# A four-layer graph attention kernel: another order of the work on three engines while the adjacency loads

**Profiler page.** One profiled execution on the slowest core, in us unless ns is written; L12 is line 12 of the kernel. 1 busy time (PEld: TensorE's weight loads), 2 busy tenths in 40 slices (PEclk: granted clock), 3 DMA queues, 4 the chain that ended last, 5 costly groups with the idle time before them and its releaser, 6 DMA issues.

```text
span 596.0 us, 7873 instructions
## 1 busy us (share of the span) xinstructions
PE 539.8 (91%) x3308; PEld 208.2 (35%) x3308; DVE 363.3 (61%) x539; ACT 260.2 (44%) x281; POOL 31.5 (5%) x31
## 2 busy tenths in 40 slices
PE   7579997998998998997988998996889999999997
PEld 6322222342232343323243223353244444433332
DVE  3888789448989548989547989547948500110000
ACT  3387964525665425665524665441144653000000
POOL 2400000211000110000100000022000000000000
PEclk9997999999999999999989999998579999999999
DMA  8977000000000000000000000000000000000000
GB/s 310 404 254 249 21 1 0 1 2 1 1 0 1 2 1 1 1 1 0 1 1 2 0 2 1 0 1 1 1 0 1 1 1 1 0 1 0 1 11 26
DMA packets 5634, 19.42 MB, mean 33 GB/s; under 512 B 608, under 2 KB 608, under 8 KB 5600
## 3 DMA queue, kind: packets, MB, share of 16 engines
q1 hardware_dynamic: 5600, 18.93, 8.7%
HBM read 18.40 MB, written 0.52 MB: 32 GB/s over the span
## 4 chain that ended last, share of the span: by engine, by line
PE 66%; DVE 21%; ACT 7%; issue 4%; POOL 1%; DMA 0%; DVEq 0%; ACTq 0%
PE PROD L766 11%; PE X L1025 9%; DVE X L1307 9%; PE PROD L1025 9%; PE X L758 7%; PE S L786 6%; ACT big L457 4%; PE X L1016 2%; PE X L1012 2%; DVE tops L1576 2%; DVE big L1319 2%; ACT big L503 1%; PE M L621 1%; PE M L720 1%; DVE big L1316 1%
## 5 line engine op out<-in xcount | busy, mean ns | idle before, releaser
L457 ACT ACTIVATE big<-X,v 128x1024 f32<-128x1024 f32 x128 | 141.6, 1113 | 104.5 <-PE X L758 104.1
L1307 DVE SCALAR_TENSOR_TENSOR X<-wB,v,aB 128x1024 f32<-128x1024 f32 x128 | 163.0, 1290 | 28.5 <-ACT big L457 27.1
L766 PE MATMUL PROD<-big,Wh 128*64 128x512 f32 x512 | 135.9, 612 | 1.5 <-ACT big L457 1.3
L758 PE MATMUL X<-nadj,bigI 128*64 128x512 bf16 x512 | 79.0, 388 | 22.0 <-DVE X L1307 21.7
L758 PEld LDWEIGHTS X<-nadj,bigI 128*64 128x64 bf16 x512 | 25.8, 110 | 105.6 <-DVE X L1307 72.1
L786 PE MATMUL S<-big,onesf 128*32 128x512 f32 x400 | 53.3, 604 | 2.4 <-DVE big L1319 2.4
L766 PEld LDWEIGHTS PROD<-big,Wh 128*64 128x64 f32 x512 | 31.6, 137 | 52.3 <-issue 29.8
L1025 PE MATMUL PROD<-big,Wh 128*64 128x512 f32 x128 | 30.6, 594 | 0.0
L390 POOL TENSOR_TENSOR rr<-var,mhalf 128x8 f32<-128x8 f32 x8 | 14.5, 1817 | 302.8 <-DVE var L1168 302.8
L1025 PE MATMUL PROD<-nadj,Wh 128*64 128x512 f32 x128 | 30.0, 593 | 0.0
L1025 PE MATMUL X<-big,Wh 128*64 128x512 f32 x128 | 28.6, 594 | 0.0
(11 more groups left out here) (290 smaller groups left out, 567.5 us busy)
## 6 DMA issues: line engine op xcount, KB each, us to landing
big<-in_adjT SPq DMA_DIRECT2D x28, 512.0 KB, 6.7
aB<-in_adjT SPq DMA_DIRECT2D x4, 512.0 KB, 6.6
cst<-in_cst SPq DMA_DIRECT2D x1, 537.0 KB, 8.0
x<-in_xT SPq DMA_DIRECT2D x1, 512.0 KB, 3.8
out<-x SPq DMA_DIRECT2D x2, 256.0 KB, 2.0
late<-in_late SPq DMA_DIRECT2D x1, 272.5 KB, 5.7
cst<-in_cst SPq DMA_DIRECT2D x1, 263.0 KB, 2.7
```

Of the source, the lines that this page charges most:

```text
L457: act.activation(prob[:, t % U, :], X[t % 2][:], ACT.Exp, bias=v2[l % 2][:, k:k + 1]).then_inc(p_ready, 1)
L758: last = pe.matmul(X[t % 2][feat(side), hh * BANK:(hh + 1) * BANK], bigI[:, feat(side)], nadj[:, k, half_cols(c, hh)], start=False, stop=T ...
L766: last = pe.matmul(PROD[c][feat(hh), :], Wh[l % 2][:, k, :], prob[:, t % U, hh * BANK:(hh + 1) * BANK], start=k == 0, stop=k == NB - 1)
L1307: dve.scalar_tensor_tensor(X[t % 2][:], wB[:, cols(c)], v8[l % 2][:, k:k + 1], aB[:, cols(c)], ALU.max, ALU.add).then_inc(x_written, 1)
```

**Timings so far.**

| what | before |
| --- | --- |
| median of 3 runs | 594.77 us (593.6 to 595.09) |
| profiled execution, its own time | 597.78 us |
| span of that execution | 596.0 us |
| PE (TensorE) busy | 539.8 us, 91% |
| DVE (VectorE) busy | 363.3 us, 61% |
| ACT (ScalarE) busy | 260.2 us, 44% |
| mean granted TensorE clock | 0.966 |

**Computes.**

```python
def gat(h, adj, W, a_src, a_dst):           # one attention layer
    Wh = h @ W
    e = (Wh @ a_src)[:, None] + (Wh @ a_dst)[None, :]
    e = jax.nn.leaky_relu(e, 0.2)
    att = softmax(where(adj > 0, e, -9e15), axis=1)
    return elu(att @ Wh)

h = maximum(layernorm(x), 0); x = x + gat(h, adj, ...)          # layer l = 0
h = maximum(layernorm(x), 0); x = x + gat(h, adj, ...)          # layer l = 1
h = maximum(layernorm(x), 0); x = x + two_gat_layers_and_mlp(h) # layers l = 2, 3
h = maximum(layernorm(x), 0)
k, q = normalised(h) @ w_k, normalised(h) @ w_q
a = adj * softmax(k @ q.T / sqrt(8)); a = a / a.sum(-1)
x = x + (a + a @ a / 2 + (a @ a) @ (a @ a) / 6) @ normalised(h)
```

**Modification.** ScalarE makes the 8-bit copies of pieces 4 and 5 before the source row of the first half and no longer between the two halves' rows. The second half's row and its broadcast move from ahead of the remaining 8-bit copies to behind the shift rows of layer 0; TensorE's instructions for them move with them. VectorE takes piece 1 behind the second clip, piece 4 ahead of the first features, and pieces 6 and 7 behind the second half's features. TensorE gets 23 more `repeat` products in three places of the load phase and one place just ahead of the loop (6, 3, 10 and 4).

```diff
@@ ScalarE
             adjacency8(1)
             adjacency8(2)
+            adjacency8(4)
+            adjacency8(5)
             w_row(0)
             w_broadcast(0)
-            adjacency8(4)
-            adjacency8(5)
-            w_row(1)
-            w_broadcast(1)
             for n in range(7, NB):
                 if not by_dve(n):
                     adjacency8(n)
@@
                 shift_rows(l, 0, 4 if l else 2)
+                w_row(2 * l + 1)
                 if l == 0:
                     adjacency8(NB + 2)
+                    w_broadcast(1)
                     adjacency8(NB + 3)
-                if l:
-                    w_row(2 * l + 1)
@@ TensorE
             for n in range(NCH):
                 features(n)
-            for n in range(NCH):
-                w_rows(n)
-                w_broadcast(n)
+            pe.wait_ge(adj_ready, 1)
+            repeat(X[1][:, BANK:CH], 6)
+            w_rows(0)
+            repeat(X[1][:, BANK:CH], 3)
+            w_broadcast(0)
+            repeat(X[1][:, BANK:CH], 10)
 
             for l in range(GAT):
                 top_levels(l)
-                if l:
-                    w_rows(2 * l + 1)
+                w_rows(2 * l + 1)
                 repeat(M, 17 if l else 8)
                 if l == 0:
                     chunk_levels(1, 0)
                     chunk_levels(1, 1)
+                    w_broadcast(1)
+                    repeat(PROD[0], 4)
@@ VectorE
             convert(0)
             clip(0)
-            convert(1)
             variance(0)
             clip(1)
+            convert(1)
             convert(2)
@@
             variance(1)
             convert(3)
             weight_norms()
-            for n in range(NCH):
-                features(n)
-                for i in range(2):
-                    feature_rows(n, i)
-                convert(4 + 2 * n)
-                convert(5 + 2 * n)
-                row_parts(n)
+            convert(4)
+            features(0)
+            for i in range(2):
+                feature_rows(0, i)
+            convert(5)
+            row_parts(0)
+            features(1)
+            for i in range(2):
+                feature_rows(1, i)
+            convert(6)
+            convert(7)
+            row_parts(1)
             convert(8)
             value_bounds()
```

**Estimate beforehand.** The prediction took ScalarE to bound the load phase before and VectorE after the change. Its sum was 594.8 - 1.9 (earlier clamp) - 0.9 (clock) = 592.0 us, range 590.3 to 594.2 us.

**After the run.** Run time stayed within half a per cent, down by 0.43%.

| what | before | after |
| --- | --- | --- |
| median | 594.93 us (20 runs, 593.55 to 598.02) | 593.06 us (20 runs, 591.43 to 595.09) |
| ratio after / before | | 0.9957, 95% interval 0.9943 to 0.997 |
| profiled execution, own time and span | 597.78 and 596.0 us | 592.21 and 590.4 us |
| mean granted TensorE clock | 0.966 | 0.977 |

The kernel became faster, by 1.9 us in the medians; the ratio stands for 2.6 us. The two spans differ by more, 5.6 us, and the trace shows that most of that isn't in the load phase.

The account below looks back on a forecast made before the run.

Parts of the forecast that it names:

- Step 1: Load phase: VectorE replaces ScalarE as bound; clamp begins at about 35.4 instead of 37.3 us, 1.9 us saved.
- Step 2: Load phase: second row and broadcast fit ScalarE's wait for first exponents, repeats TensorE's idle time, give or take 0.4 us.
- Step 3: Near 44 us, filling the gap keeps clock full, saving 1.5 to 2 us; one chance in two, worth about 0.9 us.
- its way to a slower kernel: Changed phase: clock falls elsewhere, at half twice as long; filler and late broadcast delay first mask; about 597 us, chance 0.06.
- Step 4: Everything outside the changed load phase: claimed to be untouched, with no term in the sum.
- The first term: Load phase: the earlier clamp on the top bound, counted as 1.9 us saved.
- The mis-sized term: Ahead of the loop, near 44 us: the clock's fall staying out, counted as about 0.9 us saved.

**Why the prediction was right, and where it missed.**

**The main cause.** The clamp on the top bound starts earlier: 31.88 us behind the first product instead of 33.79, 1.9 us. ScalarE no longer has two copies, the second half's row and its broadcast ahead of the six copies that the bound needs, and VectorE reaches its words sooner. Each part alone gave its share: with ScalarE's and TensorE's part the clamp came at 32.69 us, with VectorE's at 32.96, and the two gains add up to 1.93. These are single executions, and the same instructions differ by half a microsecond, by how early TensorE comes to full speed. Like against like, the gain is 1.9 us and more: where it was late, 33.79 us before against 31.88 and 31.65 in two executions of the changed load phase; where it was early, 33.29 before against 31.10 with the change less its repeats. The gain lasts: with TensorE's wait at the border of layers 2 and 3 filled by nine repeats in both kernels, the changed one took 591.56 us and the other 594.67. The 23 added repeats are no part of it that shows: without them the kernel took 0.9962 of the time before, with them 0.9957.

**Step 1: ScalarE sets the clamp, and VectorE takes over as the bound; the clamp at about 35.4 instead of 37.3 us. Right.** It came at 35.57 us in an execution whose first product was 0.18 us later. VectorE's last mask ended at 35.41 us, as forecast, and piece 4 in the gap ahead of the features gave VectorE its 0.65 us. One detail was off: the last to come was TensorE's last products, 0.16 us later, because they ran at half clock. In the second execution of this load phase, with the clock full there, the clamp followed the mask at once.

**What step 1 left out: the whole 1.9 us were counted as saved.** Behind the clamp VectorE converts pieces 18 and 19, and their transfers begin when it has freed the slots: they were issued at 32.43 us instead of 33.07, only 0.64 us sooner. So behind an earlier clamp VectorE waits for them, which it didn't before. With the clock full on the shift products the first exponents still came 6.08 us behind the clamp in two executions, instead of 5.68: 0.4 us of the saving went there.

**Step 2: the second row and the repeats fit into idle time, give or take 0.4 us. Right.** TensorE was through with them at 44.1 us, when the first exponents had been there since 43.6; the chain ran over VectorE's exponents and masks until 49.6 us, so that this cost nothing further on.

**Step 3: the fall of the clock ahead of the loop stays out in one case of two, worth 1.5 to 2 us then, 0.9 us on average. Wrong in size.** In the profiled execution of the change it did stay out. That gave only 0.83 us (42.55 against 43.38 from the first exponents to the first copy of the sums), because there VectorE and ScalarE bound the steps as soon as TensorE is fast; and in the kernel without the added repeats, where the fall came but ended at 47.6 instead of 51.1 us, this stretch took 42.63 us, 0.08 more than without a fall. Against the 0.83 us stands a fall in another place, which the prediction named only as its way to a slower kernel: the clock was at half from 34.2 to 41.1 us, and the four shift products took 2.08 us instead of 1.13. From the clamp to the first exponents it took 6.75 us, 0.67 more than with the clock full. Together the clock gave 0.2 us, not 0.9. With the 0.4 us for the pieces, 1.7 us of the clamp's 1.9 were left at the first copy of the sums.

Where this fall comes isn't settled by the change. VectorE's new order alone, without one added repeat, had it on the shift products as well (2.08 us), and a second execution of the changed load phase had it at 28.7 to 32.1 us, on level products, where it cost nothing on the chain. Twelve more repeats in TensorE's pauses between the level products went with a full clock from 20 us on and with 5.67 us from the clamp to the first exponents, but the clamp waited 0.55 us for TensorE, which was working them off. What decides the place of the fall stays open.

The Trainium skill, "TensorE: Matmul & The Clock Gate", Part 1, says of this gate that the default state is throttled, and activity releases the throttle. The traces agree in this: without any added repeats the clock was at half from 14 to 30 us, with pauses of up to 3.8 us, and came to full during the run of level products that began at 27.4 us; with the pauses filled it stayed full from 20 through 51 us.

**Step 4: the rest of the kernel is untouched. Wrong for the time, though right for the instructions.** Behind a wait of 2.0 us at the border of layers 2 and 3 the clock falls in some executions, for 2.6 us of time (56.14 against 53.51 us across it). Nine repeats there brought the median of the kernel before from 596.13 to 594.67 us. The profiled execution of the kernel before had the fall, and that with the change hadn't; this is the largest part of the 5.6 us between their spans. The last stage, also partly at half clock, took 200.62 to 201.74 us. How much of the 1.9 us in the medians of the change is due to how often the clock falls later on, these runs don't separate: 8 of 20 runs before lay above 595.6 us, and none of 20 with the change. A smaller difference goes with VectorE's order and not with chance: from the first copy of the sums to that of layer 2's second half the five kernels with the new order took 213.23 to 213.27 us, and the three with the old one 213.58 to 213.62. It arises between layers 0 and 1, where VectorE waits 2.21 instead of 1.85 us for GpSimd behind the same instructions; its cause stays open.

**The sum.** Forecast 594.8 - 1.9 - 0.9 = 592.0 us; measured 593.06. The first term came as forecast at the clamp, less 0.4 us behind it. The mis-sized term is the clock's, worth 0.2 instead of 0.9 us in the profiled load phase. That the measured gain of 1.9 us in the medians equals the first term is luck: it is a mixture of 1.7 us in the load phase of the traces and a share of the later stretches that differs from run to run.

**What to carry to other kernels.**

When an engine is freed, ask which engine comes last next, and read its last instruction ahead of the meeting point: VectorE's last mask gave the clamp to within 0.2 us. Then ask what the next step behind the meeting point needs, and whether that comes earlier too: here two pieces of the adjacency didn't, and 0.4 us went. Filler products want the same question: the 23 of the change showed no gain, and twelve more in the pauses held the clamp back by 0.55 us although they ran at a full clock. And where runs of one kernel spread over 4 us and the effect is 2 us, cut both traces at the same instructions before any difference of spans is put down to the change, and cut a second execution before a fall of the clock is: only 1.5 of 5.6 us lay in the load phase, and the fall on the shift products was absent in the second trace.

**What the runs showed of the hardware that was not expected.**

The granted clock in the rows isn't the whole of TensorE's speed early in an execution. The kernel before shows 1.00 in every window up to 44 us, yet its level products took twice as long at 30 us as with the change. The timeline of the kernel before, and then that with the change:

```profile
29.73 4.66 PE L740 MATMUL M<-big,level 128*32 128x512 fp8e4 x22
```

```profile
28.09 2.33 PE L738 MATMUL M<-big,level 128*32 128x512 fp8e4 x20 [2.44 <-DVE level L1231]
```

The copies of the first seven blocks had long been there in both; a pair every 0.42 us against one every 0.23 us is 1.2 against 2.4 GHz. The records begin with the first change of the clock, it seems, and what stands before it is shown as full. The Trainium skill, "TensorE: Matmul & The Clock Gate", Part 1, warns that the recorded events of this gate have been observed to be unreliable on trn2; here the durations are the check on them.

The moment at which TensorE comes to full speed differs between executions with the same instructions. The same column sums in the kernel before, and then in the kernel before with the border filled, which differs only 300 us later:

```profile
10.74 1.87 PE L856 MATMUL X<-cst 64*128 64x2 f32 x8
```

```profile
10.33 1.05 PE L856 MATMUL X<-cst 64*128 64x2 f32 x8
```

Counted from the first product, the features reached VectorE 0.45 us sooner in the second and the clamp came 0.5 us sooner.

A higher mean clock isn't a shorter time: of the 29 runs of the kernel before that ran together, eight with a mean of 0.974 took 595.8 to 596.2 us, and six with 0.957 took 593.6 to 594.6. Part of that can be the record, as the mean counts the early stretch as full where it isn't recorded; part is where the clock is low: with the change, the chain holds no product between 17.2 and 34.4 us.
